# Dense head attention: the near bias joined to the attention block and added to the scores by VectorE

## The edit

Both parts stand in one block. TensorE computes the band products into the score banks, and goes on to the scores of the first tile as soon as ScalarE has copied the bank out; the band buffer lies in the memory of the turned probabilities. The products with the identity are gone: VectorE adds the near part to the scores in PSUM, ahead of each maximum, and waits for its own addition. The corrections of the last two batches come at the beginning of tiles 1 and 2.

```diff
-def moa_near_bias(nc, tag, c, rel, queries, near, band_dram):
...
-def moa_attention(nc, tag, c, keys, values, queries, near, gates, out):
+def moa_attention(nc, tag, c, keys, values, queries, near, gates, out, rel, band_dram):
...
+        band = turned[:, :, :].rearrange("p (s k) n -> p s (k n)", s=2).rearrange("p s (t w) -> p s t w", w=W)
...
+        def near_range(i, k):
+            t, k0 = i % NT, k * QB
+            lo, hi = max(k0, t * P - NEAR), min(k0 + QB, t * P + P + NEAR)
+            return (lo, hi) if lo < hi else None
...
                 if i: pe.wait_ge(s_exp, C * (i - 1) + k + 1)
+                else: pe.wait_ge(s_copy, TILES - C + k + 1)
...
-                lo, hi = max(k0, t * P - NEAR), min(k0 + QB, t * P + P + NEAR)
-                if lo < hi:
-                    w0 = lo - (t * P - NEAR)
-                    mm = pe.matmul(s_ps[:, k, lo - k0:hi - k0], c.ident[:, :], near[:, i, w0:w0 + hi - lo],
-                                   start=False, stop=True, skip_group_check=True)
...
+            for t in range(TILES):
+                if t >= 4: pe.wait_ge(s_copy, t - 3)
+                pe.matmul(s_ps[:, t % 4, 0:W], queries[:, t // NT, t % NT * P:(t % NT + 1) * P], rel, start=True, stop=True).then_inc(s_band, 1)
...
+            def side(b):
+                dve.wait_ge(s_far, 4 * b + 4)
+                dve.wait_ge(s_load[b], 32)
+                if b == 0: dve.wait_ge(s_zero, 2)
+                for t in range(4 * b, 4 * b + 4):
+                    for rows, cols, k in ((slice(0, NEAR), slice(0, NEAR), 0), (slice(NEAR, P), slice(P + NEAR, WINDOW), 1)):
+                        dve.tensor_scalar(near[rows, t, cols], near[rows, t, cols], far[rows, t, k:k + 1], None,
+                                          ALU.subtract).then_inc(s_near, 1)
+            def add_near(i, k):
+                if not near_range(i, k): return
+                lo, hi = near_range(i, k)
+                w0, k0 = lo - (i % NT * P - NEAR), k * QB
+                dve.wait_ge(s_near, 8 * (i // 4 + 1))
+                dve.tensor_tensor(s_ps[:, k, lo - k0:hi - k0], s_ps[:, k, lo - k0:hi - k0], near[:, i, w0:w0 + hi - lo], ALU.add).then_inc(s_added, 1)
+                added[0] += 1
+                dve.wait_ge(s_added, added[0])
...
+            for t in range(TILES):
+                dve.wait_ge(s_copy, t + 1)
+                dve.tensor_copy(far[:, t, :], band[:, t // 4 % 2, t % 4, 0:W:W - 1]).then_inc(s_far, 1)
+                if t >= 8 and t % 4 == 3: side(t // 4 - 2)
             for i in range(TILES + 1):
+                if i in (1, 2): side(BATCHES - 3 + i)
                 if i < TILES:
                     for k in range(C):
                         if i and k == C - 1: copy(i - 1, 0); copy(i - 1, 1)
                         dve.wait_ge(s_scores, C * i + k + 1)
+                        add_near(i, k)
                         if i >= 2 and k == 0: dve.wait_ge(s_neg, i - 1)
                         dve.tensor_reduce(pmax[:, i % 2, k:k + 1], s_ps[:, k, :], AX.X, ALU.max).then_inc(s_max, 1)
```

More of the change, by code:

```diff
@@ L945, in moa_near_bias @@
     BATCHES = TILES // 4
+    C = S // QB
     with ExitStack() as ctx:
-        sb = lambda n, s: ctx.enter_context(nc.sbuf_tensor(tag + n, s, F32))
+        sb = lambda n, s, d=F32: ctx.enter_context(nc.sbuf_tensor(tag + n, s, d))
         sem = c.semaphores.of(tag)
-        band = sb("band", [P, 2, 4, W])
+        ps = lambda n, s: ctx.enter_context(nc.psum_tensor(tag + n, s, F32))
+        probs = sb("probs", [P, 2, S])
+        turned = sb("turned", [P, C, QB])
+        band = turned[:, :, :].rearrange("p (s k) n -> p s (k n)", s=2).rearrange("p s (t w) -> p s t w", w=W)
@@ L950, in moa_near_bias @@
         far = sb("far", [P, TILES, 2])
-        band_ps = ctx.enter_context(nc.psum_tensor(tag + "band_ps", [P, 4, QB], F32))
+        pmax = sb("pmax", [P, 2, C]); negmax = sb("negmax", [P, 2])
+        sums = sb("sums", [P, 2, C]); total = sb("total", [P, 2]); weight = sb("weight", [P, 2])
+        s_ps = ps("s_ps", [P, C, QB]); turn_ps = ps("turn_ps", [P, 2, QB]); acc = ps("acc", [P, 2, QB])
+        s_scores = sem("scores_ready"); s_max = sem("piece_maxima"); s_neg = sem("negmax_ready"); s_exp = sem("probs_ready")
@@ L952, in moa_near_bias @@
+        s_step = sem("weight_steps"); s_scaled = sem("probs_scaled"); s_turn = sem("turned")
+        s_copy_v = sem("turned_copied_by_vector"); s_copy_a = sem("turned_copied_by_scalar")
+        s_pv = sem("pv_done"); s_out = sem("out_ready")
         s_band = sem("band_ready"); s_copy = sem("band_copied"); s_far = sem("far_copied")
         s_store = [sem(f"band_stored{b}") for b in range(BATCHES)]
-        s_near = [sem(f"near_loaded{b}") for b in range(BATCHES)]
-        s_zero = sem("corners_zeroed"); s_out = sem("near_ready")
+        s_load = [sem(f"near_loaded{b}") for b in range(BATCHES)]
@@ L956, in moa_near_bias, with kinds @@
+        s_zero = sem("corners_zeroed"); s_near = sem("near_ready"); s_added = sem("near_added")
         block = ctx.enter_context(nc.Block())
[L958 to L972, removed]
+        def kinds(t, k0, k1):
+            cuts = [k0] + [x for x in (t * P, (t + 1) * P) if k0 < x < k1] + [k1]
+            return [(0 if a < t * P else 1 if a < (t + 1) * P else 2, a, z) for a, z in zip(cuts, cuts[1:])]
@@ L983, in load @@
                     sp.dma_start(near[NEAR * half:NEAR * (half + 1), 4 * b:4 * b + 4, NEAR * half:NEAR * half + P + NEAR],
-                                 src).then_inc(s_near[b], 16)
+                                 src).then_inc(s_load[b], 16)
             for b in range(BATCHES):
@@ L1090, in _ @@
         def _(dve):
+            added = [0]
+            def side(b):
[14 more added lines that the diff above has]
+                dve.wait_ge(s_added, added[0])
             def copy(i, k):
                 dve.wait_ge(s_turn, C * i + k + 1)
+                if i == 0: dve.wait_ge(s_store[BATCHES - 2], 16)
                 if i: dve.wait_ge(s_pv, C * (i - 1) + k + 1)
                 dve.tensor_copy(turned[:, k, :], turn_ps[:, k % 2, :]).then_inc(s_copy_v, 1)
+            for t in range(TILES):
+                dve.wait_ge(s_copy, t + 1)
+                dve.tensor_copy(far[:, t, :], band[:, t // 4 % 2, t % 4, 0:W:W - 1]).then_inc(s_far, 1)
+                if t >= 8 and t % 4 == 3: side(t // 4 - 2)
             for i in range(TILES + 1):
+                if i in (1, 2): side(BATCHES - 3 + i)
                 if i < TILES:
@@ L1125, in copy @@
                 if i: act.wait_ge(s_pv, C * (i - 1) + k + 1)
+                else:
+                    act.wait_ge(s_store[BATCHES - 1], 16)
+                    act.wait_ge(s_far, TILES)
                 act.activation(turned[:, k, :], turn_ps[:, k % 2, :], ACT.Copy).then_inc(s_copy_a, 1)
+            for t in range(TILES):
+                act.wait_ge(s_band, t + 1)
+                if t % 4 == 0 and t >= 8:
+                    act.wait_ge(s_store[t // 4 - 2], 16)
+                    act.wait_ge(s_far, t - 4)
+                act.activation(band[:, t // 4 % 2, t % 4, :], s_ps[:, t % 4, 0:W], ACT.Copy).then_inc(s_copy, 1)
             for i in range(TILES + 1):
@@ L1755, in adaln_kernel @@
                     near = deep.enter_context(nc.sbuf_tensor("near", [P, 2 * NT, WINDOW], F32))
-                    moa_near_bias(nc, "near_", c, rel[:, :], queries, near, band_dram)
-                    moa_attention(nc, "moa_", c, keys, values, queries, near, token_gates, queries)
+                    moa_attention(nc, "moa_", c, keys, values, queries, near, token_gates, queries, rel[:, :], band_dram)
                 moa_out(nc, "mo_", c, queries, rows, rows_bf, o_w, o_b, h, h)
```

## The program it belongs to

```python
q = (jnp.einsum('bsd,edh->bseh', x, q_w) + q_b) * HD ** (-0.5)
scores = jnp.einsum('bqeh,bkh->beqk', q, k)
rel_s = jnp.einsum('bqeh,rh->beqr', q, rel_table)
rel_idx = jnp.clip(pos[None, :] - pos[:, None], -MAXP, MAXP) + MAXP   # MAXP = 64
scores = scores + jnp.take_along_axis(rel_s, rel_idx[None, None], axis=-1)
p = jax.nn.softmax(scores, axis=-1)
ctx = jnp.einsum('beqk,bkh->bqeh', p, v)
out = jnp.einsum('bqeh,ehd,bqe->bqd', ctx, o_w, gates)
```

## The kernel as it stood

| | us |
|---|---|
| median of three runs | 2021.27 |
| profiled execution, its own time | 2016.99 |
| its span | 2015.1 |
| near-bias stage, 795.6 to 828.1 | 32.5 |
| attention, 828.1 to about 1148 | 320 |
| VectorE busy in 908 to 988 | 48.30 of 80 |
| TensorE busy in 908 to 988 | 79.28 of 80 |
| ScalarE busy in 908 to 988 | 31.56 of 80 |

### Its profile

One profiled execution on the slowest core, in us unless ns is written; L12 is line 12 of the kernel. 1 busy time (PEld: TensorE's weight loads), 2 busy tenths in 40 slices (PEclk: granted clock), 3 DMA queues, 4 the chain that ended last, 5 costly groups with the idle time before them and its releaser, 6 DMA issues. The chain is left out here.

```text
span 2015.1 us, 30418 instructions
## 1 busy us (share of the span) xinstructions
PE 1710.8 (85%) x10441; PEld 804.3 (40%) x10441; DVE 1316.2 (65%) x3510; ACT 991.8 (49%) x1656; POOL 137.1 (7%) x243
## 2 busy tenths in 40 slices
PE   4489999999796579699999996974899999994897
PEld 3222323232433343477777623331222222233565
DVE  2588999896394347656666583345898989846233
ACT  4347767677344434243333303342576767753442
POOL 0200000000000000000000000010000000010563
PEclk8679999999797679899999995985899999995898
DMA  3311111101100301300000000012111110025112
GB/s 115 85 53 30 46 41 41 41 23 47 33 0 0 100 1 41 106 1 1 1 1 1 1 0 1 0 38 61 49 49 51 44 50 22 22 70 165 37 43 89
DMA packets 60765, 80.74 MB, mean 40 GB/s; under 512 B 13472, under 2 KB 41688, under 8 KB 60312
## 3 DMA queue, kind: packets, MB, share of 16 engines
q1 hardware_dynamic: 57256, 72.12, 11.6%
q0 software_dynamic: 2496, 5.14, 0.9%
q10 hardware_dynamic: 864, 1.57, 0.3%
HBM read 45.56 MB, written 35.56 MB: 40 GB/s over the span
## 5 line engine op out<-in xcount | busy, mean ns | idle before, releaser
L375 ACT ACTIVATE att_probs<-att_s 128x1024 f32<-128x1024 f32 (+3 forms) x640 | 538.8, 899 | 303.1 <-PE att_s L413 194.3
L335 DVE TENSOR_REDUCE att_pmax<-att_p 128x1 f32<-128x512 f32 x768 | 484.7, 684 | 62.7 <-PE att_p L400 57.9
L400 PE MATMUL att_p<-kb,qb 64*128 64x512 bf16 (+3 forms) x1280 | 360.0, 380 | 46.5 <-DVE att_pmax L335 25.2
L432 PE MATMUL att_acc<-att_probs,vb 128*9 128x512 f32 (+3 forms) x2560 | 323.4, 560 | 0.0
L413 PE MATMUL att_s<-qb,kb 64*128 64x512 bf16 (+3 forms) x1280 | 275.4, 374 | 31.7 <-DMA qb<-att_turned 27.2
L400 PEld LDWEIGHTS att_p<-kb,qb 64*128 64x128 bf16 x1280 | 97.4, 95 | 413.2 <-DVE att_pmax L335 228.4
L334 DVE CUSTOM_DVE_ANT_0 att_masked<-att_p,consts 128x128 bf16<-128x128 f32 (+3 forms) x512 | 232.4, 485 | 39.5 <-PE att_p L400 38.3
L1134 ACT ACTIVATE moa_probs<-moa_s_ps,moa_negmax 128x512 f32<-128x512 f32 x128 | 87.8, 697 | 201.4 <-DVE moa_negmax L1104 201.4
L1075 PE MATMUL moa_acc<-moa_turned,values 128*128 128x128 f32 x1024 | 142.3, 283 | 4.7 <-DVE moa_turned L1094 3.0
L1053 PE MATMUL moa_s_ps<-keys,queries 128*128 128x512 f32 (+3 forms) x352 | 126.2, 483 | 14.6 <-PEq L946 12.9
L1075 PEld LDWEIGHTS moa_acc<-moa_turned,values 128*128 128x128 f32 x1024 | 124.1, 192 | 31.1 <-DVE moa_turned L1094 25.4
(11 more groups left out here) (267 smaller groups left out, 2241.7 us busy)
## 6 DMA issues: line engine op xcount, KB each, us to landing
o_parts<-att_o_sb SPq DMA_DIRECT2D x62, 256.0 KB, 2.4
band<-near_band SPq DMA_DIRECT2D x8, 512.0 KB, 4.3
exp_w_sb<-in_L_ffn_w SPq DMA_DIRECT2D x4, 1024.0 KB, 9.8
att_strips<-o_parts SPq DMA_DIRECT2D x12, 256.0 KB, 3.7
near<-band SPq DMA_DIRECT2D x16, 192.0 KB, 3.7
kb<-k_rows SPq DMA_DIRECT2D x28, 96.0 KB
qb<-q_rows SPq DMA_DIRECT2D x28, 96.0 KB
choice_rows<-in_empty_rows SPq DMA_DIRECT2D x1, 2515.5 KB, 9.8
```

The source lines that it names most:

```text
L335: else: dve.tensor_reduce(place, p1[:, bank, 0:w], AX.X, ALU.max).then_inc(s_free, 1)
L375: act.activation(probs[:, x%N_PROBS, :, 0:w], s2[:, x%2, :, 0:w], ACT.Exp).then_inc(s_exp, 1)
L400: mm = pe.matmul(p1[:, bank, 0:w], qb[head(h), u, i*P:(i+1)*P], kb[head(h), u, k0:k0+w], start=True, stop=True)
L432: mm = pe.matmul(acc[strip:strip+HD+1, f:QB], vb[:, 2*n+h, t, :], probs[:, e%N_PROBS, h, 0:w], start=(t == 0 or (t == 1 and b > 0)), stop= ...
```

## Measured

The edit hardly moved the run time (+0.48%).

The changed kernel takes 2028.55 us (median; the kernel before in the same comparison 2020.04 us). The ratio is 1.0048, with a 95% interval of 1.0036 to 1.0061: slower by 9.7 us (7.3 to 12.3). Medians are over all executions; ratios leave out those, met with every kernel here, that take 30 to 50 us longer, and the trace of the kernel with the corrections in the waits, further down, is of one of these. The profiled execution took 2027.62 us, its span is 2025.8 us.

What follows compares the result with a forecast made beforehand. The prediction took a ring of VectorE and ScalarE to bound each attention tile, with TensorE off the path. 2021.3 us + 16 for additions - 4 from joining gave about 2033 us, range 2017 to 2050.

Steps and rivals of the forecast that it cites:

- 16 us for the additions: In the attention: 44 additions on VectorE between scores and maximum add 15.0 us plus some 0.03 us wait each, about 16 us.
- 4 us given back by joining the stages: At the near stage's tail: first maximum 8.5 us earlier, less two corrections of 2.2 us each; net gain about 4 us.
- the ring that sets the tile: In each attention query tile: VectorE and ScalarE work in turn; VectorE idles almost only for the last exponential, 3.8 us.
- The price of one addition: On VectorE, one operand in PSUM: about 421 ns for 256 columns, 0.355 us for 192, 0.22 us for 64.
- TensorE had nothing to give back: In the attention: 44 identity products are off the path; removing them frees nothing, as VectorE waits under 1 us for scores.
- the first maximum start 8.5 us earlier: At the attention's start: VectorE takes the first maximum behind the correction ending at 822.38 us, not at 830.87.
- 4.4 us for the two corrections: In tiles 1 and 2: the last two corrections, 2.2 us each, move onto the ring.
- The forecast's other side: In the attention: additions cost some 6 us, late corrections fall into exponential waits, 8.5 us kept: 2019 us; no separate chance.

## Review

### Why the prediction was right, and where a term was off

The forecast was slower by 0.6%, 2033 us, as a sum of two terms: 16 us for the additions and 4 us given back by joining the stages. Measured: slower by 0.48% (9.7 us, interval 7.3 to 12.3).

**The main cause: VectorE's 44 additions lie on the ring that sets the tile.** With the additions alone put into the kernel before, it became 16.2 us slower (11.1 to 21.4); the forecast said 16. Each tile is a ring of VectorE (maxima, scaling) and ScalarE (exponentials), and VectorE's only idle time in it is the wait for the last exponential. That wait was 121.4 us in all 32 tiles before and 121.5 us with the additions: nothing was absorbed, and the tile grew from 9.86 to 10.40 us. The price of one addition was right too: 425, 356 and 222 ns for 256, 192 and 64 columns, where the forecast had put 421, 355 and 220 on a line through two-operand work elsewhere in the program. The Trainium skill ("VectorE: DVE Perf Modes", the section on the TRN2 errata) gives a two-operand fp32 addition of N columns as (N + 151)/0.96 ns, measured there at 512 and 2048 columns. By it the three sizes here would take 424, 357 and 224 ns (an estimate), and the trace agrees within 2 ns, for an operand and a result in PSUM.

**TensorE had nothing to give back.** It looked busy for 79.3 of 80 us, yet the forecast left it out, because VectorE waited for its scores under 1 us in all after the first maximum (by the timeline all of that lies in the first tile). A joined kernel that adds no near part, by either engine, bears this out: against the joined kernel with the identity products, TensorE's busy time in 160 us fell from 158.62 to 151.39 us and the tile stayed at 9.86 us. The Trainium skill ("Perfetto Trace Analysis", section "Identifying the Most-Contended Engine") says not to judge TensorE by its busy matmuls, and to improve first the engine with the highest occupancy, where TensorE counts by the share of its peak arithmetic that it does and by its weight loads. The first half agrees with this trace. The second, taken by the weight loads alone, does not hold here: they were busy for 61.86 of 80 us and VectorE for 48.30, and still it was the ring through VectorE that set the tile.

**The joining is the term that was mis-sized inside, though its sum lies within what was measured.** The forecast let the first maximum start 8.5 us earlier and charged 4.4 us for the two corrections (VectorE's subtraction of the far constants, 2.2 us for four tiles) that moved into tiles 1 and 2. By the traces VectorE starts on the scores 6.7 us earlier (28.5 in place of 35.2 us behind the first band product; 7.5 us earlier in a second pair of profiles). The missing 1.8 us are the correction that it waits for, which ended 26.7 us behind the first band product before and 28.5 after (28.4 and 29.2 in the second pair).

The moved corrections cost more than their own 4.4 us: with the joining alone, all behind the first maximum took 6.3 us longer. While VectorE corrects, TensorE gets no new work (3.35 us idle in tile 1 of the changed kernel, 1.21 in an ordinary tile). Behind that its granted clock was 0.60 over 3 us, where it had been 1.00, and its next 8 matmul instructions took 1.69 us in place of 1.16. ScalarE's copies waited for them, and the wait for the exponentials rose from 3.8 to 5.2 us. This second cost does not come every time. Four traces have the two corrections at these places: in six of the eight tiles the clock fell and the wait was 5.23 to 5.25 us, in the other two the clock stayed at 1.00 and the wait at 3.8. So the two corrections cost 5.8 or 7.2 us, by the trace, and the forecast had 4.4.

Moved into VectorE's waits in tiles 0 and 1, the corrections cost nothing: the kernel fell to 2.2 us above before (1.6 below to 6.1 above), 7.5 us less than the change as made, and the wait for the exponentials over all tiles was 117.1 us, against 121.5 with the additions alone: 4.4 us less, the whole duration of the two corrections. The joining alone was 2.2 us faster (7.1 faster to 2.6 slower), and by the traces its two stages took 0.2 us less than those of one profile of before and 4.3 less than those of another. The forecast's 4 us lies within this, but is not shown by it: its gain and its cost were each off by 1 to 3 us.

**What stays open.** The two parts, taken alone, add up to 16.2 - 2.2 = 14.0 us, and by two pairs of traces the two stages grew by 16.8 and 13.6 us; the whole grew by 9.7, at most 12.3. The intervals of the two parts allow it. The two stages of the kernel before varied by 4.1 us between two profiles. Outside them, where all these programs are the same, seven profiles took between 1652.7 and 1661.4 us, and the two of the kernel before 1659.5 and 1654.2. So the gap is no larger than the scatter of a single profile; whether it is all scatter was not settled. Nor was it settled what makes the granted clock fall in one execution and not in another.

**The forecast's other side did not come.** It was that the additions would be mostly hidden and the late corrections would fall into the waits. The additions were not hidden at all. The late corrections did not fall into the waits by themselves; they cost nothing only in the kernel that places them there.

### What to carry to other kernels

Before work is moved from a busy engine to an idle one, ask what ends the idle time. Where the idle engine waits inside a ring, as VectorE did here, new work must stand within that wait; the additions, which stood outside it, lengthened the tile by their full duration. Busy share told the opposite here, as TensorE was busy 99% and off the path. Where a joined block pulls leftovers of the earlier stage into the loop, place them behind the point where their engine begins to wait: the same two corrections cost 6 to 7 us at the start of a tile and nothing in the wait.

### What the runs showed of the hardware

VectorE's fp32 addition of two operands, one of them and the result in PSUM, took 425, 356 and 222 ns for 256, 192 and 64 columns.

A correction of 2.2 us at the start of a tile left TensorE without work for 1.96 to 3.35 us, where an ordinary tile of the changed kernel has 1.21. In six of eight such tiles the granted clock then fell from 1.00 (its 2.4 GHz level) part of the time to the 1.2 GHz level, as in the 0.60 over 836 to 839 us of the changed kernel: 8 matmul instructions took up to 1.92 us in place of 1.06, VectorE's wait rose from 3.8 to 5.2 us, and the correction of 2.2 us cost 3.6. The six had been idle for 2.35 to 3.35 us, the other two for 1.96 and 1.97. The idle time just ahead does not decide alone: at the end of the attention, behind the same 0.69 us, the clock over 3 us was 1.00 in one profile of the kernel before and 0.55 in the other, which cost 1.6 us.

The two stages of the kernel before varied between two profiles of the same program by 4.1 us, and with them the size of the change as read from a single pair of profiles (16.8 or 13.6 us).
